# Two gathered channel mixes with a residual: both weight tables in one array, channel first, W0 transposed ahead of the launch

## What was changed

The host joins W1 and W0 in one array `w` of shape (128, 48, 128), partition first: W1 as (c, s, d) and W0 transposed as (d, s, c). The kernel loads it with two DMAs (8 KB, then 16 KB in one run for each partition). The untransposed W0, the transposes and ScalarE's copies are gone. VectorE adds the identity to all of W1 once, and the product becomes W0 (W1 + I) = W0 W1 + W0, to which W1 is added; so GpSimd picks three matrices by copies alone. The two index vectors come in one DMA. The last two elements are stored whole, in two pieces instead of four.

```diff
         @block.sync
         def _(sp):
-            for p in range(W0_PARTS):
-                sp.dma_start(w0_sb[:, p * PART:(p + 1) * PART, :],
-                             w0_c[:, p * PART:(p + 1) * PART, :]).then_inc(w0_in[p], 16)
-            sp.dma_start(w1_sb[:, :, :], w1_c).then_inc(w1_in, 16)
+            sp.dma_start(w1_sb[:, :, :].rearrange("c s d -> c (s d)"),
+                         w[:, 0:S1, :].rearrange("c s d -> c (s d)")).then_inc(w1_in, 16)
+            sp.dma_start(w0T_sb[:, :, :].rearrange("c s d -> c (s d)"),
+                         w[:, S1:S1 + S0, :].rearrange("c s d -> c (s d)")).then_inc(w0_in, 16)
...
         @block.gpsimd
                 nc.gpsimd.tensor_copy(aT[:, k % 2, :], at).then_inc(picked, 1)
-                nc.gpsimd.tensor_copy(bw[:, k % 2, :], bb).then_inc(picked, 1)
-                nc.gpsimd.tensor_tensor(ab_sum[:, k % 2, :], a, bb, ALU.add).then_inc(picked, 1)
-
-            pool.wait_ge(idx_in, 32)
-            for p in range(W0_PARTS):
-                pool.wait_ge(w0_in[p], 16)
+                nc.gpsimd.tensor_copy(bi[:, k % 2, :], b1i).then_inc(picked, 1)
+                nc.gpsimd.tensor_copy(bw[:, k % 2, :], b1).then_inc(picked, 1)
+
+            pool.wait_ge(idx_in, 16)
             pool.wait_ge(w1_in, 16)
-            pool.wait_ge(turned_out, TGROUPS)
+            pool.wait_ge(w1i_done, 1)
+            pool.wait_ge(w0_in, 16)
...
         @block.tensor
-            pe.wait_ge(ident_done, 1)
-            for g in range(TGROUPS):
-                first = g * PER_BANK
-                if first % PART == 0:
-                    pe.wait_ge(w0_in[first // PART], 16)
-                if g >= 4:
-                    pe.wait_ge(turned_out, g - 3)
-                bank = ps_x[:, g // 2 % 2, g % 2 * BANK:(g % 2 + 1) * BANK]
-                for n in range(PER_BANK):
-                    last = nc.tensor.transpose(bank[:, n * C:(n + 1) * C], w0_sb[:, first + n, :], ident[:, :])
-                last.then_inc(turned, 1)
...
-                nc.tensor.matmul(ps_ab[:, k % 2, 0:C], aT[:, k % 2, :], bw[:, k % 2, :],
+                nc.tensor.matmul(ps_ab[:, k % 2, 0:C], aT[:, k % 2, :], bi[:, k % 2, :],
                                  start=True, stop=True).then_inc(ab_done, 1)
...
         @block.vector
+            dve.wait_ge(ident_done, 1)
+            dve.wait_ge(w1_in, 16)
+            nc.vector.tensor_tensor(w1i_sb[:, :, :], w1_sb[:, :, :],
+                                    ident[:, :].unsqueeze(1).to_broadcast([C, S1, C]),
+                                    ALU.add).then_inc(w1i_done, 1)
...
-                nc.vector.tensor_tensor(m[:, k % 2, :], ps_ab[:, k % 2, 0:C], ab_sum[:, k % 2, :],
+                nc.vector.tensor_tensor(m[:, k % 2, :], ps_ab[:, k % 2, 0:C], bw[:, k % 2, :],
                                         ALU.add).then_inc(m_done, 1)
...
         @block.scalar
-            for g in range(TGROUPS):
-                act.wait_ge(turned, g + 1)
-                bank = ps_x[:, g // 2 % 2, g % 2 * BANK:(g % 2 + 1) * BANK]
-                dst = w0T_sb[:, g * PER_BANK:(g + 1) * PER_BANK, :].rearrange("c s d -> c (s d)")
-                nc.scalar.activation(dst, bank, ACT.Copy).then_inc(turned_out, 1)
...
-            for n in range(2 * (BATCH - GROUP), 2 * BATCH):
-                b, h = n // 2, n % 2 * HALF
-                act.wait_ge(half_added, n + 1)
-                act.dma_start(out[b, :, h:h + HALF], xs[:, b % SLOTS, h:h + HALF]).then_inc(x_out_last, 16)
+            for n in range(GROUP):
+                b = BATCH - GROUP + n
+                act.wait_ge(half_added, 2 * b + 2)
+                act.dma_start(out[b, :, :], xs[:, b % SLOTS, :]).then_inc(x_out_last, 16)
```

More of the change, by code:

```diff
@@ L16, with cond_resid_kernel @@
 from contextlib import ExitStack
-def cond_resid_kernel(nc, x, subj, cond, w0, w1, out):
+def cond_resid_kernel(nc, x, idx, w, out):
     f32 = mybir.dt.float32
     ALU = mybir.AluOpType
-    ACT = mybir.ActivationFunctionType
     BATCH, C, T = x.shape
-    S0, S1 = w0.shape[0], w1.shape[0]
+    GROUP = 2
+    S1 = 16
+    S0 = w.shape[1] - S1
     BANK = 512
@@ L28, in cond_resid_kernel @@
     SLOTS = 16
-    GROUP = 2
     GROUPS = SLOTS // GROUP
     TURNS = BATCH // SLOTS
[L32 to L37, removed]
+    assert C == 128 and HALF == 2 * BANK and BATCH == TURNS * SLOTS
     x_c = x.rearrange("b c t -> c b t")
     out_c = out.rearrange("b c t -> c b t")
-    w0_c = w0.rearrange("s c d -> c s d")
-    w1_c = w1.rearrange("s c d -> c s d")
     ctx = ExitStack()
@@ L52, in cond_resid_kernel @@
         xs = sb("xs", [C, SLOTS, T])
-        w0_sb = sb("w0_sb", [C, S0, C])
+        w1_sb = sb("w1_sb", [C, S1, C])
+        w1i_sb = sb("w1i_sb", [C, S1, C])
         w0T_sb = sb("w0T_sb", [C, S0, C])
-        w1_sb = sb("w1_sb", [C, S1, C])
-        subj_sb = sb("subj_sb", [1, BATCH], subj.dtype)
-        cond_sb = sb("cond_sb", [1, BATCH], cond.dtype)
+        idx_sb = sb("idx_sb", [1, 2 * BATCH], idx.dtype)
         ident = sb("ident", [C, C])
         aT = sb("aT", [C, 2, C])
+        bi = sb("bi", [C, 2, C])
         bw = sb("bw", [C, 2, C])
-        ab_sum = sb("ab_sum", [C, 2, C])
         m = sb("m", [C, 2, C])
@@ L67, in cond_resid_kernel @@
         idx_in = sem("idx_in")
-        w0_in = [sem(f"w0_in{p}") for p in range(W0_PARTS)]
         w1_in = sem("w1_in")
+        w0_in = sem("w0_in")
         x_in = [sem(f"x_in{s}") for s in range(GROUPS)]
@@ L74, in cond_resid_kernel @@
         ident_done = sem("ident_done")
-        turned = sem("turned")
-        turned_out = sem("turned_out")
+        w1i_done = sem("w1i_done")
         picked = sem("picked")
@@ L81, in cond_resid_kernel, with slots_of @@
         half_added = sem("half_added")
+        def slots_of(s):
+            return xs[:, s * GROUP:(s + 1) * GROUP, :]
         block = ctx.enter_context(nc.Block())
@@ L86, in _ @@
         def _(sp):
-            for p in range(W0_PARTS):
-                sp.dma_start(w0_sb[:, p * PART:(p + 1) * PART, :],
-                             w0_c[:, p * PART:(p + 1) * PART, :]).then_inc(w0_in[p], 16)
-            sp.dma_start(w1_sb[:, :, :], w1_c).then_inc(w1_in, 16)
+            sp.dma_start(w1_sb[:, :, :].rearrange("c s d -> c (s d)"),
+                         w[:, 0:S1, :].rearrange("c s d -> c (s d)")).then_inc(w1_in, 16)
+            sp.dma_start(w0T_sb[:, :, :].rearrange("c s d -> c (s d)"),
+                         w[:, S1:S1 + S0, :].rearrange("c s d -> c (s d)")).then_inc(w0_in, 16)
             for s in range(GROUPS):
-                sp.dma_start(xs[:, s * GROUP:(s + 1) * GROUP, :],
-                             x_c[:, s * GROUP:(s + 1) * GROUP, :]).then_inc(x_in[s], 16)
+                sp.dma_start(slots_of(s), x_c[:, s * GROUP:(s + 1) * GROUP, :]).then_inc(x_in[s], 16)
             with sp.Fori(1, TURNS) as t:
@@ L97, in _ @@
                     src = x_c[:, bass.ds(t * SLOTS + s * GROUP, GROUP), :]
-                    sp.dma_start(xs[:, s * GROUP:(s + 1) * GROUP, :], src).then_inc(x_in[s], 16)
+                    sp.dma_start(slots_of(s), src).then_inc(x_in[s], 16)
         @block.gpsimd
@@ L107, in pick @@
             def pick(b, k):
-                i = pool.value_load(subj_sb[0:1, bass.ds(b, 1)], min_val=0, max_val=S0 - 1)
-                j = pool.value_load(cond_sb[0:1, bass.ds(b, 1)], min_val=0, max_val=S1 - 1)
-                a = w0_sb[:, bass.ds(i, 1), :].rearrange("c a d -> c (a d)")
+                i = pool.value_load(idx_sb[0:1, bass.ds(b, 1)], min_val=0, max_val=S0 - 1)
+                j = pool.value_load(idx_sb[0:1, bass.ds(b + BATCH, 1)], min_val=0, max_val=S1 - 1)
                 at = w0T_sb[:, bass.ds(i, 1), :].rearrange("c a d -> c (a d)")
-                bb = w1_sb[:, bass.ds(j, 1), :].rearrange("c a d -> c (a d)")
+                b1i = w1i_sb[:, bass.ds(j, 1), :].rearrange("c a d -> c (a d)")
+                b1 = w1_sb[:, bass.ds(j, 1), :].rearrange("c a d -> c (a d)")
                 nc.gpsimd.tensor_copy(aT[:, k % 2, :], at).then_inc(picked, 1)
-                nc.gpsimd.tensor_copy(bw[:, k % 2, :], bb).then_inc(picked, 1)
-                nc.gpsimd.tensor_tensor(ab_sum[:, k % 2, :], a, bb, ALU.add).then_inc(picked, 1)
-            pool.wait_ge(idx_in, 32)
-            for p in range(W0_PARTS):
-                pool.wait_ge(w0_in[p], 16)
+                nc.gpsimd.tensor_copy(bi[:, k % 2, :], b1i).then_inc(picked, 1)
+                nc.gpsimd.tensor_copy(bw[:, k % 2, :], b1).then_inc(picked, 1)
+            pool.wait_ge(idx_in, 16)
             pool.wait_ge(w1_in, 16)
-            pool.wait_ge(turned_out, TGROUPS)
+            pool.wait_ge(w1i_done, 1)
+            pool.wait_ge(w0_in, 16)
             for k in range(2):
@@ L167, in turn @@
                     product_x(t, s, first)
-            pe.wait_ge(turned_out, TGROUPS)
             product_ab(0, 0)
@@ L206, in _ @@
         def _(act):
-            act.dma_start(subj_sb[:, :], subj.rearrange("(a n) -> a n", a=1)).then_inc(idx_in, 16)
```

(28 more changed lines are left out.)

## The computation

```python
# x: (64, 128, 2048) float32; itok_B_0_30, itok_B_0_15: (64,) int32
# L0_cond_weights: (32, 128, 128), L1_cond_weights: (16, 128, 128) float32
x = x + einsum('bct,bcd->bdt', x, L0_cond_weights[itok_B_0_30])
x = x + einsum('bct,bcd->bdt', x, L1_cond_weights[itok_B_0_15])
```

## The kernel as it stood

| what | value |
|---|---|
| time, median of 3 runs | 332.45 us (332.36 to 332.66) |
| span of the profiled execution | 330.6 us |
| PE busy | 260.7 us (79%) |
| DVE busy | 169.6 us (51%) |
| POOL busy | 60.9 us (18%) |
| ACT busy | 5.8 us (2%) |
| bytes moved by DMA | 137.47 MB, mean 416 GB/s |
| of these read from HBM, written | 70.26 MB, 67.11 MB |
| mean granted TensorE clock | 0.942 |

### Profiler output for the unedited kernel

How to read it: one execution, slowest core, us unless ns; L and a number is a source line. 1 busy time by engine, 2 the same in 40 slices (tenths; PEclk the granted TensorE clock), 3 DMA queues, 4 the chain that set the end, 5 groups by cost and what they waited for, 6 DMA issues and landing times.

```text
span 330.6 us, 3122 instructions
## 1 busy us (share of the span) xinstructions
PE 260.7 (79%) x672; PEld 123.7 (37%) x672; DVE 169.6 (51%) x192; ACT 5.8 (2%) x9; POOL 60.9 (18%) x199
## 2 busy tenths in 40 slices
PE   4399999988897978977699879777977979887740
PEld 3244444433343433433244434333433434433310
DVE  0027677766364566455347536556553645645440
ACT  3300000000000000000000000000000000000000
POOL 0132223222122121212202212211212221212000
PEclk9969999999798999999879979999997998999995
DMA  8999999999999999999999999999999999999996
GB/s 221 350 423 418 428 428 425 427 428 425 426 428 428 428 427 428 428 428 426 425 428 427 428 428 428 427 428 428 427 428 428 428 426 427 428 425 428 428 426 259
DMA packets 22412, 137.47 MB, mean 416 GB/s; under 512 B 1156, under 2 KB 5252, under 8 KB 6276
## 3 DMA queue, kind: packets, MB, share of 16 engines
q1 hardware_dynamic: 13392, 70.26, 51.7%
q10 hardware_dynamic: 9012, 67.11, 48.0%
HBM read 70.26 MB, written 67.11 MB: 415 GB/s over the span
## 4 chain that ended last, share of the span: by engine, by line
DMA 46%; PE 41%; issue 5%; DVE 2%; SPq 2%; POOLq 0%; POOL 0%; DVEq 0%; ACTq 0%
PE ps_x L159 39%; DMA xs<-x 27%; DMA out<-xs 19%; PE ps_ab L147 2%; DVE xs L191 1%; SPq L88 1%; DVE m L183 1%; SPq L90 1%; POOLq L109 0%; POOLq L110 0%; POOL ab_sum L116 0%; POOL bw L115 0%; SPq L98 0%; ACTq L218 0%; POOL aT L114 0%
## 5 line engine op out<-in xcount | busy, mean ns | idle before, releaser
L159 PE MATMUL ps_x<-xs,m 128*128 128x512 f32 x512 | 245.7, 625 | 45.7 <-DMA xs<-x 29.1
L191 DVE TENSOR_TENSOR xs<-ps_x,xs 128x1024 f32<-128x1024 f32 x128 | 156.8, 1225 | 130.8 <-PE ps_x L159 130.8
L159 PEld LDWEIGHTS ps_x<-xs,m 128*128 128x128 f32 x512 | 97.1, 200 | 150.8 <-issue 133.1
L114 POOL COPY aT<-w0T_sb 128x128 f32 x64 | 18.5, 289 | 240.3 <-issue 239.1
L147 PEld LDWEIGHTS ps_ab<-bw,aT 128*128 128x128 f32 x128 | 24.6, 194 | 36.3 <-issue 34.4
L147 PE MATMUL ps_ab<-bw,aT 128*128 128x128 f32 x128 | 25.4, 281 | 5.8 <-POOL ab_sum L116 5.8
L116 POOL TENSOR_TENSOR ab_sum<-w_sb 128x128 f32 x64 | 29.0, 454 | 0.0
L183 DVE TENSOR_TENSOR m<-ps_ab,ab_sum 128x128 f32<-128x128 f32 x64 | 18.0, 281 | 18.5 <-PE ps_ab L147 18.5
L115 POOL COPY bw<-w_sb 128x128 f32 x64 | 18.8, 293 | 0.2 <-issue 0.2
L141 PE MATMUL ps_x<-ident,w_sb 128*128 128x128 f32 x32 | 5.9, 360 | 5.4 <-DMA w_sb<-w 5.4
L141 PEld LDWEIGHTS ps_x<-ident,w_sb 128*128 128x128 f32 x32 | 5.1, 189 | 6.1 <-issue 4.9
## 6 DMA issues: line engine op xcount, KB each, us to landing
xs<-x SPq DMA_DIRECT2D x32, 2048.0 KB, 39.2
out<-xs ACTq DMA_DIRECT2D x31, 2048.0 KB, 29.4
w_sb<-w SPq DMA_DIRECT2D x4, 512.0 KB, 5.9
out<-xs ACTq DMA_DIRECT2D x4, 512.0 KB, 10.8
subj_sb<-subj ACTq DMA_DIRECT2D x1, 0.2 KB
cond_sb<-cond ACTq DMA_DIRECT2D x1, 0.2 KB
w_sb<-w SPq DMA_DIRECT2D x1, 0.5 KB, 8.9
```

Source lines behind the costliest of these rows:

```text
L114: nc.gpsimd.tensor_copy(aT[:, k % 2, :], at).then_inc(picked, 1)
L159: last = nc.tensor.matmul(ps_x[:, h, n * BANK:(n + 1) * BANK], m[:, s % 2, :], xs[:, s, col:col + BANK], start=True, stop=True)
L191: nc.vector.tensor_tensor(xh, ps_x[:, h, :], xh, ALU.add).then_inc(half_added, 1)
```

## Measured

The edit saved 0.82% of the run time.

The changed kernel takes 329.75 us (median of 4 runs, 329.5 to 330.23), the kernel before on the same chip 332.44 us (332.36 to 332.66). The ratio is 0.9918, 95% interval 0.9904 to 0.9932: 2.7 us less. The profiled span went from 330.6 to 328.0 us.

A forecast was written before the change was run, and what follows sets the result against it. The prediction took the DMA engines to bound the kernel where the change acts. Its terms summed as 332.45 - 3.4 (weights) + 0.3 (coarser last stores) = 329.3 us, with a range of 328.2 to 330.7 us.

The forecast's parts named there:

- the DMA engines bound the kernel: Where the change acts, the DMA engines set the pace, at 418 to 428 GB/s from the third slice on; TensorE never for long.
- the time lies in the bytes missing at the start: First 16 us: 4,480 KB moved, worth 10.5 us at 428 GB/s, so 5.5 us are lost there.
- The term of 3.4 us for the weights: Start of the kernel: weights in runs of 8 and 16 KB instead of 512 bytes save 3.4 us of the 5.5 us lost.
- 2.1 us of idle lead: First 4 us, DMA share 0.47: about 2.1 us idle before the first packet, which stay.
- the gain reaches the end undiminished: From the weights to the end: x queues behind the weights, so everything behind moves up by the gain.
- The charge of 0.3 us for the coarser last stores: Very end: two stores of 1 MB may leave the 16 engines less even, costing 0.3 us.
- the transposes and ScalarE's copies ran in the shadow of the transfers: Start, beside the weight loads: this work was hidden, so removing it gives nothing by itself.
- The rival forecast of 333.6 us: End: computation fixes the last store's start, and that store takes 2.4 us instead of 1.2 us; slower had a chance of 0.03.
- the addition of the identity hides under the load of W0: Start: VectorE's new addition of the identity runs while W0 loads, with no cost in the sum.

## Looking back

### Why the prediction held, and where a term was off

The main cause of the 2.7 us is the length of the runs in which the weights are read: 512 bytes before, 8 and 16 KB after. With runs of 512 bytes put back and everything else left changed, the kernel took 333.11 us beside 332.61 us for the one before: nothing of the gain was left. The kernel before, given only the two long loads, took 330.41 us: 2.2 us of the gain. From 4 to 12 us the DMA engines moved 295 GB/s before and 420 to 432 GB/s after. The Trainium skill ("DMA: Bandwidth & Descriptors", Specifications) puts the smallest transfer for line rate at 512 B or more. This kernel doesn't bear that out: runs of 512 bytes moved at 295 to 298 GB/s and long ones at 428, and the measurement decides.

- That the DMA engines bound the kernel, and that the time lies in the bytes missing at the start, held. The first 16 us carried 4,480 KB before and 5,744 KB after. Everything behind moved up with them: VectorE's last addition ended at 318.9 us before and at 316.0 us after.
- The term of 3.4 us for the weights (what the bytes missing in the first 16 us are worth, less 2.1 us of idle lead) was too large. It measured 1,264 KB / 428 GB/s = 2.95 us. The step that failed is the one by which all of the first 16 us but 2.1 us of idle lead would run at 428 GB/s. 1,104 KB, 2.6 us, are still lost there, 1,080 of them in the first 4 us, where the first packets come slowly. The changed kernel, microsecond by microsecond (us; busy by engine; clock; DMA share; GB/s):

```profile
1.00:2.00 1.00, 0.00 (x0) 0.00 (x0) 0.00 (x0) 0.29 (x1) 1.00 0.52 74
2.00:3.00 1.00, 0.00 (x0) 0.00 (x0) 0.00 (x0) 0.00 (x0) 1.00 0.60 172
3.00:4.00 1.00, 0.00 (x0) 0.00 (x0) 0.00 (x0) 0.00 (x0) 1.00 0.99 385
```

- A share of 0.52 with 74 GB/s means engines with packets in flight that have moved little. The prediction counted the lead by the share and took the rest as full speed. What slows the first packets no run shows.
- That the gain reaches the end undiminished was not quite so: between 26 and 32 us the changed kernel moved 388 GB/s, the one before 419, and over 16 to 60 us it lost 138 KB, 0.3 us, more. The dip came with the changed kernel, with its last stores in four pieces (386) and with W0 in four parts (375), but with the weights in runs of 1 KB the rate was 422. It came too, but later, with the two long loads put in the kernel before: 356 GB/s from 34 to 36 us, 1.5 us behind the start of the issue of its first stores (32.5 us), where the changed kernel has 360 GB/s from 28 to 30 us, with its first stores issued from 26.6 us. So where it comes, it follows the first stores, and the work taken from the chip is not what brings it. It came in all four kernels that load W1 first, in runs of 8 KB, and in none of the others. Its cause was not found. The changed kernel, then the one before with the two long loads, which has ACT busy ahead of POOL:

```profile
28.00:30.00 2.00, 2.00 (x8) 1.03 (x7) 1.51 (x2) 0.77 (x3) 1.00 0.96 360
```

```profile
34.00:36.00 2.00, 2.00 (x7) 0.98 (x6) 1.51 (x3) 0.00 (x0) 0.91 (x3) 1.00 0.99 356
```

- The charge of 0.3 us for the coarser last stores (two of 1 MB instead of four of 512 KB) did not show. In the last 12 us the kernel before moved 3.74 MB and the changed one 3.75 MB, so nothing was lost there. With the four pieces put back the changed kernel took 330.3 us, ratio 0.9926 (0.9909 to 0.9942) against 0.9918 (0.9904 to 0.9932), which resolves neither a cost nor a gain of that size. So the number came this close partly by luck: two misses of about 0.4 and 0.3 us that made the forecast low, and one of 0.3 us that made it high, leave 329.3 forecast beside 329.75 us measured.
- That the transposes and ScalarE's copies ran in the shadow of the transfers held, within some 0.7 us. The kernel before, given only the two long loads, took 330.41 us (ratio 0.9927, 0.9912 to 0.9942). The changed kernel with the same last stores, in four pieces, and without any of that work had 0.9926 (0.9909 to 0.9942). This was so although VectorE's first addition came at 25.7 us, instead of 22.7 us before and 19.6 us after the change. The rival forecast of 333.6 us, by which the computation and not the DMA fixes when the last store can start, falls with this: in that kernel VectorE's last addition still ended at 311.1 us, 17.6 us before the end.
- That the addition of the identity hides under the load of W0 held: it ran from 5.85 to 8.14 us, while W0 landed some 9.4 us after its load was issued at 1.26 us, and GpSimd picked the first matrix at 12.28 us.
- The long runs alone, in the order and the parts of the kernel before (runs of 4 KB, then 8 KB), gave only 1.8 us (ratio 0.9947, 0.993 to 0.9964; the intervals of this kernel and the changed one just touch). They moved 376 GB/s from 4 to 8 us. The changed kernel with W0 in four parts, W1 ahead, moved 394 GB/s there and had a ratio of 0.9932 (0.9916 to 0.9949). The three kernels with one load of W0 in runs of 16 KB moved 426 to 436 GB/s there. So part of that shortfall goes with the four parts. The kernel before with the two long loads moved 424 and 426 GB/s from 8 to 16 us with its transposes running, so the transposes took nothing from the transfers there. How much is the shorter run, the number of loads or their order was not separated.

### What to carry to other kernels

Where the DMA engines are the bound, look for stretches with a full share and few GB/s, and price them as bytes missing at the kernel's own full rate; then make the runs longer on the side that can be laid out ahead. Do not count work on other engines beside such transfers as a gain: here its removal bought nothing that could be measured. Take the start-up from a stretch that already has long runs, not from the idle time of one with short runs.

### What the runs showed of the hardware

The rate followed the length of the contiguous run, not the size of the packet. With 16 engines, one run of 512 bytes comes to 16 x 512 / 298 = 27.5 ns, one of 1 KB to 16 x 1,024 / 355 = 46.2 ns, one of 8 KB to 16 x 8,192 / 428 = 306 ns. The line through the last two has 9.0 ns for each run and 18.6 ns for each 512 bytes. It gives 27.6 ns (297 GB/s) for 512 bytes, as was measured, and 158 ns (416 GB/s) for 4 KB. In runs of 4 KB the changed kernel with its last two elements stored in four pieces moved 419 GB/s at its end, and the one with W0 in four parts 412 GB/s from 6 to 10 us; but the kernel before with its four parts in runs of 4 KB moved only 376 GB/s from 4 to 8 us, which the line doesn't explain. That the cost is a fixed one for each run is inferred from these rates. The length of the runs and the distance between them in HBM changed together, and no run took them apart.

Four runs of 512 bytes gathered in one packet of 2.0 KB moved at 298 GB/s, in the changed kernel with runs of 512 bytes put back. The load of W1 in the kernel before shows the same, here from 10 to 12 us:

```profile
DMA packets 286, 0.59 MB, mean 293 GB/s; under 512 B 0, under 2 KB 0, under 8 KB 286
```

Single runs in packets of their own (the load of W0 in the kernel before, from 4 to 8 us) moved at 295 GB/s, so the gathering brought nothing. The Trainium skill ("DMA: Bandwidth & Descriptors", Why small descriptors are slow (HBM only)) names a fixed overhead that joining descriptors in a packet makes smaller, and one for each descriptor that it doesn't, and finds joining worthwhile only for descriptors of 256 B or less. The rates here agree with that as far as 512 bytes go; that there is little to win by joining at 512 bytes is what the 298 beside the 295 GB/s shows.
